# Self attention stepped by two pairs of heads instead of one, and the gate logits split four and four

## The diff under test

Self attention takes two pairs in a step: 16 steps. TensorE computes the scores of both pairs one after the other, then the values or the output projection where one is due (values for four pairs at a time), the queries of the next two pairs, and between and behind these the transposes of the two pairs of the step before. The transposes of the two heads of a pair go to banks 4 and 5. The rotated part of the queries alternates between banks 6 and 7; the absorbed parts of two pairs share bank 0, which one pair's scores hold at other times, and ScalarE scales both in one instruction. Within a pair's scores the products with the absorbed part come first, those with the rotated part after; the matmuls are the same ones. The values and the projection move from bank 5 to bank 7. Maxima, exponentials and divisions are put in a new order on VectorE and ScalarE, and the products behind the last step are woven with its rest in another way. The gate logits are computed in two parts of four tiles, each with its bank, with the transposes of the last two tiles between them.

The diff, cut to what the text above names:

```diff
-            def queries(pair, col, n):
-                need(pe, s["q_rot_mul"], n)
-                for i in range(3):
-                    if i == 2:
-                        need(pe, s["q_abs"], n)
-                    dst = bank[6][:, i * N:(i + 1) * N] if i < 2 else bank[7][:, 0:N]
+            def rotary_queries(n):
+                pair, col = n % HP, n // HP * N
+                need(pe, s["q_rot_mul"], n - 1)
+                for i in range(2):
+                    dst = bank[6 + n % 2][:, i * N:(i + 1) * N]
                     w = qw[:, i * HP + pair, :]
                     nc.tensor.matmul(dst, w, qa_hi[:, col:col + N], start=True, stop=False)
                     mm = nc.tensor.matmul(dst, w, qa_lo[:, col:col + N], start=False, stop=True)
                 mm.then_inc(s["q_mm"], 1)
+            def absorbed_queries(g):
+                need(pe, s["s_exp"], 4 * g - 3)
+                for j in range(2):
+                    pair, col = (2 * g + j) % HP, g // 4 * N
+                    dst = bank[0][:, j * N:(j + 1) * N]
+                    w = qw[:, 2 * HP + pair, :]
+                    nc.tensor.matmul(dst, w, qa_hi[:, col:col + N], start=True, stop=False)
+                    mm = nc.tensor.matmul(dst, w, qa_lo[:, col:col + N], start=False, stop=True)
+                mm.then_inc(s["q_abs_mm"], 1)
             def scores(b, p):
-                g = HP * b + p
-                need(pe, s["q_abs"], g + 1)
-                need(pe, s["q_rot_add"], g + 1)
-                need(pe, s["s_exp"], 2 * g - 2)
+                n = HP * b + p
+                need(pe, s["q_abs"], n // 2 + 1)
+                need(pe, s["s_exp"], 2 * n - 2)
                 sides = [(i, slice(64 * i, 64 * i + 64)) for i in range(2)]
+                keys_of = lambda q: slice(b * N, b * N + (q + 1) * P)
+                blocks = lambda q: slice(q * P, q * P + (q + 1) * P)
                 for q in range(2):
-                    n = (q + 1) * P
-                    for part, keys in ((HP, k_abs), (0, k_rot)):
-                        for i, rows in sides:
-                            nc.tensor.matmul(bank[2 * (p % 2) + i][:, q * P:q * P + n], q_sb[rows, part + p, q * P:(q + 1) * P],
-                                             keys[rows, b * N:b * N + n], start=part == HP, stop=False,
-                                             tile_position=(64 * i, 0))
+                    for i, rows in sides:
+                        nc.tensor.matmul(bank[2 * (p % 2) + i][:, blocks(q)], q_sb[rows, HP + p, q * P:(q + 1) * P],
+                                         k_abs[rows, keys_of(q)], start=q == 0, stop=False, tile_position=(64 * i, 0))
+                need(pe, s["q_rot_add"], n + 1)
+                for q in range(2):
+                    for i, rows in sides:
+                        nc.tensor.matmul(bank[2 * (p % 2) + i][:, blocks(q)], q_sb[rows, p, q * P:(q + 1) * P],
+                                         k_rot[rows, keys_of(q)], start=False, stop=False, tile_position=(64 * i, 0))
                     for own in (True, False):
                         for i, rows in sides:
                             eye, mask = (B_IDENT, B_MASK) if own else (B_HALVES, B_HALVES + P)
                             mm = nc.tensor.matmul(bank[2 * (p % 2) + i][:, 2 * q * P:(2 * q + 1) * P], cb[rows, eye:eye + P],
-                                                  cb[rows, mask:mask + P], start=False, stop=not own,
+                                                  cb[rows, mask:mask + P], start=False, stop=q == 1 and not own,
                                                   tile_position=(64 * i, 0))
                             if q == 1 and not own:
                                 mm.then_inc(s["s_mm"], 1)
...
+            def turn(n):
+                for i in range(2):
+                    need(pe, s["s_norm"], 2 * n + i + 1)
+                    need(pe, s["p_out"], 2 * n - 1 + i)
+                    for c in range(3):
+                        mm = nc.tensor.transpose(bank[4 + i][:, c * P:(c + 1) * P], p_sb[:, n % 4, i, c * P:(c + 1) * P], ident)
+                    mm.then_inc(s["p_mm"], 1)
+            def values(b, quad):
+                need(pe, s["p_out"], 2 * (HP * b + 4 * quad + 4))
+                for first in (4 * quad, 4 * quad + 2):
                     for c in range(2):
-                        for n, i in heads:
+                        for n, i in [(first + k, i) for k in range(2) for i in range(2)]:
                             j = 32 * (2 * (n % 2) + i)
                             v = (2 * n + i) * VP
                             cols = slice(0, N) if c == 0 else slice(N, N + P)
-                            mm = nc.tensor.matmul(bank[5][j:j + VP, c * P:N], v_all[:, 2 * (b - (p < 3)) + c, v:v + VP],
+                            mm = nc.tensor.matmul(bank[7][j:j + VP, c * P:N], v_all[:, 2 * b + c, v:v + VP],
                                                   pT[n % 4][:, i, cols],
-                                                  start=pair % 4 == 1 and c == 0, stop=pair % 4 == 3 and c == 1,
+                                                  start=first % 4 == 0 and c == 0, stop=first % 4 == 2 and c == 1,
                                                   tile_position=(0, j))
-                            if c == 1:
+                            if first % 4 == 2 and c == 1:
                                 mm.then_inc(s["pv_mm"], 1)
-                if p == 3 and b > 0:
-                    pe.wait_ge(s["o_out"], 2 * b)
-                    for q in range(2):
-                        for grp in range(2):
-                            mm = nc.tensor.matmul(bank[5][:, q * D:(q + 1) * D], oT[:, grp, q * P:(q + 1) * P],
-                                                  wo[:, grp, :], start=grp == 0, stop=grp == 1)
-                    mm.then_inc(s["wo_mm"], 1)
+            def project(b, dst):
+                pe.wait_ge(s["o_out"], 2 * b + 2)
+                for q in range(2):
+                    for grp in range(2):
+                        mm = nc.tensor.matmul(dst[:, q * D:(q + 1) * D], oT[:, grp, q * P:(q + 1) * P],
+                                              wo[:, grp, :], start=grp == 0, stop=grp == 1)
+                mm.then_inc(s["wo_mm"], 1)
+            def self_step(b, u):
+                g = 4 * b + u
+                more = g + 1 < 4 * B
+                scores(b, 2 * u)
+                scores(b, 2 * u + 1)
+                if u == 1 and b > 0:
+                    values(b - 1, 1)
+                if u == 2 and b > 0:
+                    project(b - 1, bank[7])
+                if u == 3:
+                    values(b, 0)
+                if more:
+                    rotary_queries(2 * g + 2)
+                    absorbed_queries(g + 1)
+                if g >= 1:
+                    turn(2 * g - 2)
+                if more:
+                    if u == 1:
+                        need(pe, s["o_out"], 2 * b)
+                    if u == 2:
+                        need(pe, s["x2_out"], b)
+                    if u == 3:
+                        need(pe, s["o_out"], 2 * b + 1)
+                    rotary_queries(2 * g + 3)
+                if g >= 1:
+                    turn(2 * g - 1)
...
-            queries(0, 0, 0)
-            queries(1, 0, 1)
+            rotary_queries(0)
+            absorbed_queries(0)
+            rotary_queries(1)
             pe.wait_ge(s["wo_in"], 16)
             for b in range(B):
-                for p in range(HP):
-                    self_step(b, p, True)
+                for u in range(4):
+                    self_step(b, u)
...
             pe.wait_ge(s["fold_in"], 128)
             pe.wait_ge(s["q_rot_mul"], B * HP)
             fold_u(0)
-            self_step(B, 0, False)
-            pe.wait_ge(s["q_abs"], B * HP)
+            pe.wait_ge(s["q_abs"], B * HP // 2)
+            pe.wait_ge(s["o_out"], 2 * B - 1)
             fold_u(1)
-            self_step(B, 1, False)
-            self_step(B, 2, False)
+            turn(B * HP - 2)
             for pair in range(HP):
                 if pair % 4 == 0:
                     pe.wait_ge(s["fu_out"], pair // 4 + 1)
...
                                           start=True, stop=True, tile_position=(64 * i, 0))
                     if pair == HP - 1:
                         mm.then_inc(s["fv_mm"], 1)
+            turn(B * HP - 1)
             of_wkckv = lambda pair, i: wkckv[:, 2 * pair + i, :]
             of_v = lambda pair, i: v_f[:, i, pair, :]
             fold_pairs(range(0, 4), (2, 3), of_wkckv, woT, "ff_mm")
-            self_step(B, 3, False)
+            values(B - 1, 1)
             pe.wait_ge(s["fv_out"], 2)
-            fold_pairs(range(0, 4), (6, 7), of_v, wq, "fa_mm")
+            fold_pairs(range(0, 2), (6,), of_v, wq, "fa_mm")
+            project(B - 1, bank[5])
+            fold_pairs(range(2, 4), (7,), of_v, wq, "fa_mm")
             fold_pairs(range(4, 8), (0, 1), of_wkckv, woT, "ff_mm")
...
```

(172 more changed lines are left out.)

## What the kernel has to compute

```python
# 1. self attention, 16 heads in 8 pairs, 4 batches, causal
q = x @ Wqa @ Wqb; q_nope, q_pe = q[..., :16], q[..., 16:]
ckv = x @ Wkva; compressed_kv, k_pe = ckv[..., :64], ckv[..., 64:]
scores = jnp.einsum('bnhd,bmhd->bhnm', qf, kf) * scale      # qf, kf: plain part and rotated part
probs = jax.nn.softmax(jnp.where(mask, scores, min), axis=-1)
x = x + (probs @ v) @ Wo
# 2. cross attention against ctx_512, added to x
# 3. mixture of experts, 8 experts, best 2 of each row
logits = jnp.einsum('td,de->te', layernorm(x), gate_w)
top_logits, top_idx = jax.lax.top_k(logits, 2)
top_w = jax.nn.softmax(top_logits, axis=-1)
x = x + sum_of_the_two_experts(layernorm(x), top_idx, top_w)
```

## Where the time went without the edit

| what | value |
| --- | --- |
| time, median of 3 runs | 484.59 us (484.21 to 485.46) |
| time of the profiled execution | 485.19 us |
| span in its profile | 483.4 us |
| mean granted TensorE clock | 0.985 |
| TensorE (PE) busy | 443.5 us, 92% |
| VectorE (DVE) busy | 333.2 us, 69% |
| ScalarE (ACT) busy | 281.6 us, 58% |
| GpSimd (POOL) busy | 92.0 us, 19% |

### Profiler output for the unedited kernel

How to read it: one execution, slowest core, us unless ns; L and a number is a source line. 1 busy time by engine, 2 the same in 40 slices (tenths; PEclk the granted TensorE clock), 3 DMA queues, 4 the chain that set the end, 5 groups by cost and what they waited for, 6 DMA issues and landing times.

```text
span 483.4 us, 10475 instructions
## 1 busy us (share of the span) xinstructions
PE 443.5 (92%) x3410; PEld 348.1 (72%) x3411; DVE 333.2 (69%) x932; ACT 281.6 (58%) x840; POOL 92.0 (19%) x98
## 2 busy tenths in 40 slices
PE   5879999999999898799989989988987999999991
PEld 5447878787877666577877877866735888888870
DVE  3957877777777555888658748928486776777750
ACT  3147776776776564687547738716316666666640
POOL 3822111111111000000000000000012445445532
PEclk9999999999999999999999999999979999999996
DMA  8960000000000008960000000000301232332321
GB/s 305 419 263 3 1 1 3 1 1 1 1 3 1 1 1 327 426 293 1 2 22 2 1 22 1 1 22 2 108 2 34 41 55 48 51 57 44 51 36 22
DMA packets 10296, 32.37 MB, mean 67 GB/s; under 512 B 1392, under 2 KB 6896, under 8 KB 8576
## 3 DMA queue, kind: packets, MB, share of 16 engines
q1 hardware_dynamic: 6416, 26.59, 13.8%
q0 software_dynamic: 3840, 5.25, 6.7%
HBM read 26.85 MB, written 4.98 MB: 66 GB/s over the span
## 4 chain that ended last, share of the span: by engine, by line
PE 79%; DVE 7%; ACT 6%; DMA 3%; issue 2%; POOL 0%; ACTq 0%; SPq 0%; DVEq 0%; POOLq 0%
PE bank L639 10%; PE bank L329 9%; PE bank L659 6%; PE bank L346 6%; PE bank L511 6%; PE bank L521 6%; PE bank L500 6%; PE bank L488 5%; PE bank L479 5%; PE bank L374 2%; PE bank L315 2%; ACT cp L1173 2%; PE bank L316 2%; PE bank L648 2%; DMA out<-y_sb,put_row 2%
## 5 line engine op out<-in xcount | busy, mean ns | idle before, releaser
L1173 ACT ACTIVATE cp<-bank,s_neg 128x256 f32<-128x256 f32 x128 | 60.3, 495 | 23.4 <-DVE s_neg L841 21.1
L1004 DVE TENSOR_TENSOR w_part<-moe_w,w_part 128x1024 fp32r<-128x1024 f32 x40 | 48.8, 1221 | 26.3 <-ACT w_part L1243 25.5
L639 PE MATMUL bank<-w_part,xgT 128*128 128x512 f32 x240 | 60.2, 399 | 0.9 <-DVE xgT L1018 0.9
L1115 ACT ACTIVATE cp<-bank,s_neg 128x128 f32<-128x128 f32 (+1 forms) x128 | 52.1, 423 | 2.7 <-DVE s_neg L794 2.3
L639 PEld LDWEIGHTS bank<-w_part,xgT 128*128 128x128 f32 x240 | 43.6, 188 | 9.7 <-DVE xgT L1018 1.2
L1243 ACT CAST w_part<-moe_w 128x1024 fp32r x40 | 41.6, 1042 | 12.7 <-issue 10.6
L841 DVE TENSOR_REDUCE s_neg<-bank 128x2 f32<-128x512 f32 x64 | 41.0, 684 | 9.9 <-PE bank L488 9.4
L1327 POOL TENSOR_TENSOR q_sb<-q_sb,work 128x256 f32<-128x256 f32 x32 | 23.2, 726 | 106.8 <-DVE work L773 106.8
L1370 POOL DMA_INDIRECT out<-y_sb,put_row x20 | 31.7, 1585 | 39.0 <-DVE y_sb L1025 31.1
L659 PE MATMUL bank<-moe_w,hT 128*128 x160 | 37.9, 380 | 0.8 <-ACT hT L1261 0.8
L861 DVE TENSOR_SCALAR cp<-cp,s_inv 128x256 f32<-128x256 f32 x128 | 36.5, 350 | 1.1
(11 more groups left out here) (191 smaller groups left out, 950.6 us busy)
## 6 DMA issues: line engine op xcount, KB each, us to landing
moe_w<-in_moe SPq DMA_DIRECT2D x8, 1536.0 KB, 16.7
wq<-in_wq SPq DMA_DIRECT2D x1, 2048.0 KB, 15.7
woT<-in_woT SPq DMA_DIRECT2D x1, 2048.0 KB, 20.9
x_sb<-in_x SPq DMA_DIRECT2D x1, 1024.0 KB, 4.9
cp<-in_wq_rot SPq DMA_DIRECT2D x1, 1024.0 KB, 8.9
wkcq_a<-in_wkcq_a SPq DMA_DIRECT2D x1, 1024.0 KB, 11.1
out<-x_sb SPq DMA_DIRECT2D x4, 256.0 KB, 2.2
xn_dram<-xn SPq DMA_DIRECT2D x4, 256.0 KB, 2.9
```

What stands on the lines that cost most here:

```text
L639: mm = nc.tensor.matmul(bank[5 * j + i][:, :], xgT[:, px, k, :], w_part[:, j, pw, cols], start=k == n == 0, stop=k == KC - 1 and n == 2)
L1004: nc.vector.tensor_tensor(w_part[:, j, 1, cols], moe_w[:, bass.ds(e, 1), cols].rearrange("p a n -> p (a n)"), w_part[:, j, 0, cols].bitcas ...
L1115: mm = nc.scalar.activation(p_sb[:, p % 4, i, blk], bank[2 * (p % 2) + i][:, blk], ACT.Exp, bias=s_neg[:, p, k:k + 1], accum_out=s_sum[:, ...
L1173: mm = nc.scalar.activation(cp[:, pair % 4, i, q * N:(q + 1) * N], bank[2 * (pair % 2) + i][:, q * N:(q + 1) * N], ACT.Exp, bias=s_neg[:, ...
```

## Timing with the edit

Faster: a run takes 1.4% less time than it did.

The changed kernel takes 478.84 us (median of 4 runs, 477.80 to 479.54) against 485.02 us of the kernel before on the same chip (4 runs): a ratio of 0.9864, 95% interval 0.9838 to 0.9891, or 6.2 us less.

The account below looks back on a forecast made before the run. TensorE was taken to set the pace in self attention. Fewer passages 6 us, less 2 us for new waits, leave 4 us; the end adds 1 us, gate logits 0.5 us: 484.6 - 5.5 = 479.1 us, range 474 to 484 us.

Parts of the forecast that it names:

- Fewer such passages: Self attention, TensorE's gaps between whole-array work and half-row tiles: halving them saves about 0.4 us per two pairs, 6 us over 15 steps.
- Joining the values of four pairs: Self attention, values once per four pairs: saves half of the 0.2 us around the values on either side, per two pairs.
- New waits in the steps: Self attention: 2 us lost as absorbed queries wait for an exponential and second transposes for ScalarE's copies standing behind exponentials.
- The other wait: Self attention steps: absorbed queries now wait for an exponential in bank 0; part of the 2 us for new waits.
- The end behind the last step: Rewoven end of self attention: gives back about 1 us, mostly a wait such as the 0.92 us ahead of transposes.
- The gate logits: Gate logits in two halves: last transposes and their 0.77 us wait overlap other tiles, VectorE searches more behind; 0.5 us gained.
- VectorE's longer search: Gate logits: VectorE has four tiles instead of two to search behind the last transposes, counted within the 0.5 us gain.
- The way to the other side: Self attention: VectorE and ScalarE set the pace, 16 steps add 5 us, about 489 us; slower by over 0.3%: chance 0.14.
- VectorE's slack: Self attention: 14.6 us in 100 us, about 1.1 us per two pairs, which VectorE's longer order might spend.

## Looking back

### Why the prediction was right in its sum and wrong in its terms

The time fell by 6.2 us, from 485.02 to 478.84 us, where a fall of 5.5 us to 479.1 us was forecast. The main cause is less time lost by TensorE between its matmuls: it passes half as often between half-row tiles and whole-array work, at 0.32 to 0.35 us for each way there and back, and it waits less for ScalarE's copies behind the steps and at the gate logits. In the profiled executions this and what it cost in new waits come to 2.6 us in the steps of self attention, 2.4 us in the products of weights behind them and 1.1 us in the gate logits and what follows up to the token list; the time up to the first scores grew by 0.5 us. Term by term:

- Fewer such passages (the scores are half-row tiles, each head on one half of TensorE's rows; queries and transposes use the whole array), forecast at 0.4 us per two pairs and 6 us in all: this held. With the first queries put back between the two scores of a step, a step without values grew from 6.64 to 6.96 us with the same matmuls, and three later ones by 0.34 or 0.35 us: 0.32 to 0.35 us for one passage and its way back. The forecast had 0.17 us ahead of the scores, which its rows showed, and 0.1 us behind them, which no run shows; the runs leave 0.15 to 0.18 us there. Joining the values of four pairs adds less than was counted, 0.07 us per two pairs: the values take 1.44 us for four pairs (from 106.59 to 108.03 us) against twice 0.79 us before (from 100.76 to 101.55 us). With the late copies taken out by putting ScalarE's copies first, a whole batch took 30.64 us (78.42 to 109.06 us) against 32.33 us before: 0.42 us per two pairs. The Trainium skill, page "TensorEngine Tiling (Array Packing)", section "Key Properties", says that changing the tiling mode, not just the tile, drains TensorE. The trace agrees: weight loads stand idle for 0.17 us at each passage to half-row tiles, with nothing late, and the whole way there and back costs 0.32 to 0.35 us.
- New waits in the steps, forecast at 2 us: this is the step that failed in size. With ScalarE's copies of the first transposes ahead of its scaling of the absorbed queries the steps took 119.40 instead of 121.75 us, so the copies that came late cost 2.35 us; the last step, which has no further queries to put between its transposes, waits another 1.25 us. Together 3.6 us: the steps gained 2.6 us and not 4 us. That the second transposes would wait for copies of the first had been foreseen, but behind exponentials; the swap shows that it is the scaling of the absorbed queries that the copies stood behind. The other wait (absorbed queries waiting for an exponential) does not show: TensorE's weight loads and matmuls have no idle time ahead of them in any step of the profile.
- The end behind the last step, forecast at 1 us: 2.36 us. The term was sized by one wait; there were three in the kernel before, of 0.93 and 0.92 us ahead of transposes and 0.81 us ahead of the values. With the old order put back but both heads' transposes in two banks and the values joined, the stretch took 25.17 us, between 26.52 us before and 24.16 us after. So the order gives 1.01 us (the wait ahead of the values falls from 0.92 to 0.38 us, a gap ahead of later transposes from 0.87 to 0.46 us), and the other 1.35 us come with the old order too: the waits of 0.93 and 0.92 us between the two heads' transposes are gone. Whether the second bank or the transposes' standing together removes them was not taken apart.
- The gate logits, forecast at 0.5 us: 1.11 us, and 1.06 us in the same stretch with this part alone, where the kernel took 484.02 us against 485.27 us. VectorE's longer search cost 0.42 us: from its last maxima to the token list 355.08 - 345.26 = 9.82 us against 360.85 - 351.45 = 9.40 us. The wait of 0.77 us went, as forecast. What the term missed stood in the profile: the eight matmuls behind that wait ran at a granted clock of 0.52, 0.22 us each instead of 0.12 us, which is 0.8 us more that the new order saves in these two profiles. That saving is not sure in every profile: with ScalarE's copies first, the stretch took 14.55 us, a gain of 0.65 us, with a clock of 0.77 in the same place.
- Not in the sum at all: the start. From the first queries to the first scores the changed kernel takes 36.76 - 34.75 = 2.01 us against 36.27 - 33.47 = 2.80 us, since the second queries no longer wait 0.85 us for a rotation in the one bank; but the first queries came 1.28 us later in its profile, from code that is the same in both (see below).

The way to the other side, VectorE and ScalarE setting the pace, did not come: VectorE is busy for 16.36 us of a 20 us window and ScalarE for 14.21 us. The 14.6 us in 100 us that were taken as VectorE's slack are the idle time ahead of one of its instructions; its 15.30 us of work in 20 us before left 23.5 us in 100. A mild form of that way did come, though not through the sum of work but through the order of ScalarE's: 2.35 us of the steps went by swapping two of its operations.

So that the total came so near was luck: too small a price for the waits (by 1.6 us) and a later start (0.5 us) nearly cancel too small gains at the end and at the gate (by 1.4 and 0.6 us).

### What to carry to other kernels

Where TensorE is the pace, idle times of its weight loads count even where its matmuls look busy for 100%: work in the same tiling is worth putting together, 0.32 to 0.35 us here for each way there and back. Joining work makes longer blocks, and what hands a bank back between them (here a copy) has to stand ahead of work that can wait: one swap on ScalarE, an engine with idle time, took the kernel from 478.84 to 476.16 us. An idle time of nearly the same size in each step (0.20 to 0.32 us here), put down to nothing by the profile, can still be a wait for another engine; move the suspected releaser before calling it a fixed cost.

### What was not expected of the hardware

The same matmuls of the projections (L292), ahead of any changed code, ran slowly at first in the changed kernel. PEld of the kernel before there:

```profile
17.63 0.19 PEld L292 LDWEIGHTS bank<-xnT,first_w 128*128 128x128 f32 x1 [0.24 <-issue]
18.06 0.19 PEld L292 LDWEIGHTS bank<-xnT,first_w 128*128 128x128 f32 x1 [0.24 <-issue]
```

The same of the kernel after:

```profile
18.29 0.34 PEld L292 LDWEIGHTS bank<-xnT,first_w 128*128 128x128 f32 x1 [0.52 <-issue]
19.15 0.34 PEld L292 LDWEIGHTS bank<-xnT,first_w 128*128 128x128 f32 x1 [0.52 <-issue]
```

They come every 0.86 us instead of every 0.43 us, up to about 21.7 us, and a matmul of this line lasts up to 1192 ns where the median is 592 ns. That is the ratio of the two clock levels, 1.2 and 2.4 GHz, though the record of the granted clock reads 1.00 in this stretch in both kernels. It is seen in the profiles of all four kernels with the changed steps, and in neither of the two with the old ones (before, and the gate part alone), though the steps come only later. Ahead of it TensorE had made the same transposes in both, with 0.97 us idle behind them after and 1.36 us before. An idle stretch does not tell the two apart: ahead of these weight loads it was 1.34 us in the kernel after and also with the gate part alone, which ran at the full rate. Why the rate differs stays open. The 24 matmuls took 13.02 us instead of 10.88 us; part of that fell into a wait that the kernel before has behind them, and the first queries came 1.28 us late.

The second half of the gate logits (sixteen matmuls) took 1.90 us after. With ScalarE's copies put first in the steps and the same order on TensorE, it took 2.36 us at a granted clock of 0.77:

```profile
340.45:342.80 2.35, 2.35 (x18) 2.27 (x16) 0.67 (x8) 2.07 (x3) 0.00 (x0) 0.77 1.01 342
```

TensorE had no idle time ahead of these matmuls in either. So up to 0.5 us of this stage change from kernel to kernel without any change in its order.
